# Token attention adds score products in place, its feed-forward starts further ahead, and causal attention begins one slot sooner

**Profile.** How to read it: one execution, slowest core, us unless ns; L and a number is a source line. 1 busy time by engine, 2 the same in 40 slices (tenths; PEclk the granted TensorE clock), 3 DMA queues, 4 the chain that set the end, 5 groups by cost and what they waited for, 6 DMA issues and landing times.

```text
span 593.1 us, 9242 instructions; the slowest of 8 cores (583.5 to 593.1 us)
## 1 busy us (share of the span) xinstructions
PE 483.9 (82%) x3418; PEld 412.3 (70%) x3418; DVE 436.6 (74%) x783; ACT 295.6 (50%) x535; POOL 174.5 (29%) x167
## 2 busy tenths in 40 slices
PE   2797999989699987687678759798488778998894
PEld 2786999879588986565468647687477645555793
DVE  3685889998656778998937876799857776664543
ACT  2462655546245865599946721000035356676531
POOL 0121203595500373633511159137002310000101
PEclk9998999989799998879888996999699899999998
DMA  8478321000001220112102110010001100200001
GB/s 236 150 190 229 107 77 54 2 14 15 27 1 31 71 86 13 62 63 64 62 14 68 41 67 1 27 55 27 1 4 43 55 8 20 80 1 1 1 2 36
DMA packets 12428, 31.23 MB, mean 53 GB/s; under 512 B 2400, under 2 KB 4832, under 8 KB 12000
## 3 DMA queue, kind: packets, MB, share of 16 engines
q1 hardware_dynamic: 10560, 25.27, 14.6%
q0 software_dynamic: 1536, 4.72, 2.2%
q10 hardware_dynamic: 288, 0.66, 0.4%
HBM read 27.75 MB, written 2.88 MB: 52 GB/s over the span
## 4 chain that ended last, share of the span: by engine, by line
PE 49%; DVE 28%; ACT 9%; issue 8%; DMA 3%; POOL 2%; DVEq 0%; POOLq 0%; SPq 0%; ACTq 0%
PE banks L849 9%; DVE all_lut_buffers L563 5%; PE banks L867 4%; PE banks L2335 4%; PE banks L2366 3%; PE banks L2252 3%; ACT a_probs L1535 3%; PE banks L1450 3%; PE banks L2313 2%; PE banks L1422 2%; PE banks L1833 2%; PE banks L1398 2%; PE banks L1371 2%; DVE a_big L1998 2%; DVE all_shared L1953 2%
## 5 line engine op out<-in xcount | busy, mean ns | idle before, releaser
L584 POOL TENSOR_SCALAR all_lut_bit<-all_lut_buffers 128x384 uint8<-128x384 bf16 (+1 forms) x36 | 43.5, 1208 | 110.3 <-DVE all_lut_buffers L563 75.1
L541 ACT ACTIVATE all_lut_buffers<-all_lut_low_bit,all_lut,all_lut_steps 128x384 f32<-128x384 bf16 x96 | 66.0, 704 | 6.7 <-DVE all_lut_buffers L563 6.7
L563 DVE COPY_PREDICATED all_lut_buffers<-all_lut_bit,all_lut_buffers 128x384 f32<-128x384 uint8 x84 | 66.4, 790 | 2.7 <-ACT all_lut_buffers L541 1.5
L709 POOL TENSOR_TENSOR all_rstd<-all_mean_var,all_eps 128x2 f32<-128x2 f32 x16 | 3.3, 208 | 200.8 <-DVE all_mean_var L699 195.8
L1535 ACT ACTIVATE a_probs<-banks 128x1024 f32<-128x1024 f32 (+1 forms) x48 | 45.8, 956 | 16.0 <-PE banks L1422 12.5
L1618 DVE TENSOR_REDUCE a_q_pad<-banks 128x4 f32<-128x1024 f32 x32 | 38.7, 1222 | 13.8 <-PE banks L1398 13.7
L849 PE MATMUL banks<-all_xT,f_act 128*128 128x256 f32 x280 | 45.6, 295 | 2.5 <-DVE all_xT L759 2.5
L849 PE MATMUL banks<-all_xT,f_mul 128*128 128x256 f32 x280 | 43.6, 287 | 0.0
L849 PEld LDWEIGHTS banks<-all_xT,f_act 128*128 128x128 f32 x280 | 38.6, 196 | 3.8 <-DVE all_xT L759 3.6
L1398 PE MATMUL banks<-a_kT,a_qT 128*128 128x512 f32 x96 | 36.0, 448 | 6.4 <-DVE a_q_pad L1616 5.7
L849 PEld LDWEIGHTS banks<-all_xT,f_mul 128*128 128x128 f32 x280 | 38.6, 195 | 0.0
(11 more groups left out here) (230 smaller groups left out, 1236.9 us busy)
## 6 DMA issues: line engine op xcount, KB each, us to landing
all_shared<-in_a_q SPq DMA_DIRECT2D x4, 512.0 KB, 10.6
a__26112_54<-in_a_out SPq DMA_DIRECT2D x3, 512.0 KB, 12.0
all_shared<-in_f_act SPq DMA_DIRECT2D x1, 1024.0 KB, 7.4
all_shared<-in_f_mul SPq DMA_DIRECT2D x1, 1024.0 KB, 10.1
all_shared<-in_f_down SPq DMA_DIRECT2D x1, 1024.0 KB, 13.1
a__26112_54<-in_f_act SPq DMA_DIRECT2D x2, 512.0 KB, 9.4
a__26112_54<-in_f_mul SPq DMA_DIRECT2D x2, 512.0 KB, 7.7
a__26112_54<-in_f_down SPq DMA_DIRECT2D x2, 512.0 KB, 4.1
```

The lines of the kernel that those rows point to most:

```text
L541: self.nc.scalar.activation(self.leaf(c, v), self.low_bit[:, c % 2], ACT.Identity, scale=self.steps[:, v:v + 1], bias=self.lut[:, 2 * v:2 ...
L563: dve.copy_predicated(to, self.bit[:, c % 2, 3 - bit], of).then_inc(self.merged, 1)
L584: pool.tensor_scalar(to, of, self.THRESHOLDS[k], None, ALU.is_ge).then_inc(self.compared, 1)
```

**Starting point.**

- time, median of 3 runs: 591.35 us (591.25 to 592.1)
- profiled execution, its own time: 594.87 us
- span of its slowest core (of 8: 583.5 to 593.1): 593.1 us
- busy: PE, DVE, ACT, POOL: 483.9 (82%), 436.6 (74%), 295.6 (50%), 174.5 us (29%)
- chain that ended last, by engine: PE 49%, DVE 28%, ACT 9%, issue 8%, DMA 3%, POOL 2%

**Reference program.**

```python
x = _layernorm(x + _L0_attn_ref(x, ...)); x = _layernorm(x + _L0_ffn_ref(x, ...))   # a0, f0 in the kernel
x = _layernorm(x + _L1_attn_ref(x, ...)); x = _layernorm(x + _L1_ffn_ref(x, ...))   # a1 (causal), f1
x = _layernorm(x + _L2_attn_ref(x, ...)); x = _layernorm(x + _L2_ffn_ref(x, ...))   # a2 (token), f2
x = _layernorm(x + _L3_attn_ref(x, ...)); x = _layernorm(x + _L3_ffn_ref(x, ...))   # a3, f3

def _L1_attn_ref(x, Wqkv, Wo):            # 16 heads of 16, interleaved rope, causal softmax over keys
    ...
    scores = jnp.einsum('bhqd,bhkd->bhqk', q, k) / math.sqrt(D)
    scores = jnp.where(causal, scores, -jnp.inf)
    attn = jax.nn.softmax(scores, axis=-1)
    op = jnp.einsum('bhqk,bhkd->bhqd', attn, v)
    return op.transpose(0, 2, 1, 3).reshape(B, S, E) @ Wo

def _L2_attn_ref(h_t, ...):               # attention among the 16 heads of one token
    cq, ckv = h_t @ Wc + bc, h_t @ Wckv + bckv
    q = concatenate([(cq @ Wcq + bcq), rope(cq @ Wqr + bqr)])    # 16 heads of 16 + 8
    k = concatenate([(ckv @ Wck + bck), rope(h_t @ Wkr + bkr)])
    v = ckv @ Wv + bv
    scores = jnp.einsum('bsid,bsjd->bsij', q, k) * SCALER        # i, j are heads
    attn = jax.nn.softmax(scores, axis=-1)
    return jnp.einsum('bsij,bsjd->bsid', attn, v).reshape(b, s, DKQV) @ Wo + bo

def _L2_ffn_ref(x, w1, w2, w3):           # ternary weights, 704 hidden
    return bitlinear(sigmoid(bitlinear(x, w1)) * bitlinear(x, w2), w3)
```

**Patch.** In a2 the reduction of four products into `some` is replaced by an addition of the last two products onto the two ahead of them, in place. TensorE takes 14 operands in place of 13 and waits for the addition ahead of operand 12 of 16. `prepare 0` (weights of f2) moves ahead of the second products of tile 1.

`normalise 0` moves ahead of the weighings of tile 2, and the first steps of f2 move with it: f2's `x_split 0`, `hidden 0`, `hidden 1` and `hidden 2` stand behind `first_weighted 2`, `other_weighted 2`, `first_weighted 3` and `gather 1`, and its `down 0` stands behind `values 3`.

For a1, `turn_x`, `x_split` and `sides 0` stand one `down` step earlier, `sides 1` stands ahead of the last `down`, and `split 0` ahead of `normalise 1`. For a3 `sides 1` moves ahead of the last `down` as well, and `split 0` likewise. The clearing of kT is done in two halves, the second behind `scores 0`.

```diff
@@ -1150,7 +1150,7 @@
         s, i = divmod(g, Q_TURNS)
         return ([("turn", ("k", s, i))] if i < K_TURNS else []) + [("turn", ("q", s, i))]
 
-    schedule = [("set_pads", 0), ("turn_x", 0), ("x_split", 0), ("sides", 0), ("sides", 1), ("v", 0), ("clear", 0), ("split", 0), ("split", 1), ("turn_x", 1), ("x_split", 1)]
+    schedule = [("set_pads", 0), ("turn_x", 0), ("x_split", 0), ("sides", 0), ("sides", 1), ("v", 0), ("clear", 0), ("clear", 1), ("split", 0), ("split", 1), ("turn_x", 1), ("x_split", 1)]
     second = {1: [("sides", 2)], 2: [("sides", 3), ("split", 2)], 3: [("v", 1), ("split", 3)]}
     for g in range(AHEAD):
         schedule += turns_of(g)
@@ -1518,8 +1518,8 @@
             if which != "k":
                 nc.scalar.copy(qT[:, s, 2 * i:2 * i + 2].rearrange("p b q -> p (b q)"), bank_of[k]).then_inc(turn_copied, 1)
                 return
-            if turn_count[k] == 1:
-                act.wait_ge(set_up, 4)
+            if K_TURNS * s + i in (0, K_RING // 2):
+                act.wait_ge(set_up, 4 + (K_TURNS * s + i) // (K_RING // 2))
             if K_TURNS * s + i >= K_RING:
                 act.wait_ge(scoresT_ready, PER_GROUP * (K_TURNS * s + i + 1 - K_RING))
             for j in range(0, PER_BLOCK, 2):
@@ -1585,8 +1585,8 @@
             if which != "k":
                 return
             dve.wait_ge(turned, turn_count[k])
-            if turn_count[k] == 1:
-                dve.wait_ge(set_up, 4)
+            if K_TURNS * s + i in (0, K_RING // 2):
+                dve.wait_ge(set_up, 4 + (K_TURNS * s + i) // (K_RING // 2))
             if K_TURNS * s + i >= K_RING:
                 dve.wait_ge(scoresT_ready, PER_GROUP * (K_TURNS * s + i + 1 - K_RING))
             for j in range(1, PER_BLOCK, 2):
@@ -1660,10 +1660,12 @@
             pool.memset(f32(q_pad).rearrange("p s t (h e) -> p (s t h) e", e=SLOT)[:, :, GUARD:SLOT], 0.0).then_inc(set_up, 1)
             pool.memset(v.rearrange("p s t h e -> p (s t h) e")[:, :, dims:QUAD], 1.0).then_inc(set_up, 1)
 
-        def clear_others(_):
-
-            pool.wait_ge(*handed_over[3])
-            pool.memset(f32(kT).rearrange("p r b j q -> p (r b j q)"), 0.0).then_inc(set_up, 1)
+        def clear_others(half):
+
+            if half == 0:
+                pool.wait_ge(*handed_over[3])
+            slots = slice(half * K_RING // 2, (half + 1) * K_RING // 2)
+            pool.memset(f32(kT)[:, slots].rearrange("p r b j q -> p (r b j q)"), 0.0).then_inc(set_up, 1)
 
         def sum_rotated(n):
 
@@ -1686,7 +1688,7 @@
 QKDIM = 24
 CHUNK = 8
 SCORE_RING = 3
-REDUCED = 4
+PAIRED = 2
 
 
 def token_stage(nc, m_, i, turned_x, norm, bank, handed_over, consts, heads, nope, rope, scale, w, split, kept, shared, big, beside=Beside()):
@@ -1709,13 +1711,13 @@
 
     schedule = [("set_up", 0), ("turn_x", 0), ("x_split", 0), ("latents", 0), ("bias_residual", 0), ("project", 0), ("rotate", 0),
                 ("first_products", 0), ("turn_x", 1), ("x_split", 1), ("other_products", 0), ("latents", 1), ("some", 0),
-                ("project", 1), ("rotate", 1), ("bias_residual", 1), ("first_products", 1), ("other_products", 1), ("some", 1),
-                ("scores", 0), ("prepare", 0), ("shift", 0), ("exp", 0), ("scores", 1), ("weigh", 0), ("shift", 1), ("exp", 1),
+                ("project", 1), ("rotate", 1), ("bias_residual", 1), ("first_products", 1), ("prepare", 0), ("other_products", 1), ("some", 1),
+                ("scores", 0), ("shift", 0), ("exp", 0), ("scores", 1), ("weigh", 0), ("shift", 1), ("exp", 1),
                 ("first_weighted", 0), ("other_weighted", 0), ("values", 0), ("weigh", 1), ("project", 2), ("first_weighted", 1), ("other_weighted", 1),
                 ("values", 1), ("prepare", 1), ("rotate", 2), ("first_products", 2), ("other_products", 2), ("some", 2), ("gather", 0), ("project", 3),
                 ("rotate", 3), ("first_products", 3), ("other_products", 3), ("some", 3), ("scores", 2), ("out", 0), ("scores", 3),
                 ("prepare", 2), ("shift", 2), ("exp", 2), ("weigh", 2), ("measure", 0), ("shift", 3), ("exp", 3), ("prepare", 3),
-                ("first_weighted", 2), ("other_weighted", 2), ("values", 2), ("weigh", 3), ("normalise", 0), ("first_weighted", 3),
+                ("normalise", 0), ("first_weighted", 2), ("other_weighted", 2), ("values", 2), ("weigh", 3), ("first_weighted", 3),
                 ("other_weighted", 3), ("values", 3), ("gather", 1), ("out", 1), ("measure", 1), ("normalise", 1)]
     lat = m_.sb("lat", [P, 2, SEQS, TOK], F32R)
     bias_rows = m_.sb("bias_rows", [P, 2 * TOK], F32R)
@@ -1727,7 +1729,6 @@
     score_prod = shared.take(SCORE_RING, CHUNK, WIDTH)
     value_prod = big.take(2, CHUNK, WIDTH)
     prod_rope = big.take(2, CHUNK, WIDTH)
-    some = m_.sb("some", [P, 2, WIDTH])
     neg_max = m_.sb("neg_max", [P, 2, heads])
     shifted = m_.sb("shifted", [P, 2, heads, heads])
     probs = m_.sb("probs", [P, 2, heads, heads])
@@ -1743,7 +1744,7 @@
     lat_ready, lat_hi, lat_lo = m_.sem("lat_ready"), m_.sem("lat_hi"), m_.sem("lat_lo")
     q_ready, kv_ready, q_copied = m_.sem("q_ready"), m_.sem("kv_ready"), m_.sem("q_copied")
     turned_parts, rotated_ready, rope_used = m_.sem("turned_parts"), m_.sem("rotated_ready"), m_.sem("rope_used")
-    score_made, score_used, some_ready, some_used = m_.sem("score_made"), m_.sem("score_used"), m_.sem("some_ready"), m_.sem("some_used")
+    score_made, score_used, paired = m_.sem("score_made"), m_.sem("score_used"), m_.sem("paired")
     rope_made, rope_ready = m_.sem("rope_made"), m_.sem("rope_ready")
     scores_ready, max_ready, shifted_ready, probs_ready = m_.sem("scores_ready"), m_.sem("max_ready"), m_.sem("shifted_ready"), m_.sem("probs_ready")
     summed, inverted, shares_ready = m_.sem("summed"), m_.sem("inverted"), m_.sem("shares_ready")
@@ -1826,16 +1827,15 @@
                 take(4 + n)
             bank = pS[n % 2][:, 0:WIDTH]
             for k in range(2):
-                own = range(CHUNK) if k == 0 else range(CHUNK - REDUCED)
 
                 pe.wait_ge(score_made, 2 * n + k + 1)
-                for d in own:
+                for d in range(CHUNK) if k == 0 else range(CHUNK - PAIRED):
+                    if k == 1 and d == CHUNK - 2 * PAIRED:
+
+                        pe.wait_ge(paired, n + 1)
                     last = pe.matmul(bank, consts["ident"], score_prod[:, (2 * n + k) % SCORE_RING, d], start=k == 0 and d == 0, stop=False,
                                      skip_group_check=True)
                 last.then_inc(score_used, 1)
-
-            pe.wait_ge(some_ready, n + 1)
-            pe.matmul(bank, consts["ident"], some[:, n % 2], start=False, stop=False, skip_group_check=True).then_inc(some_used, 1)
 
             pe.wait_ge(rope_ready, n + 1)
             for d in range(CHUNK // 2):
@@ -1947,7 +1947,6 @@
             q = q_plain[:, n % 2].rearrange("p h d -> p d h")
 
             wait(dve, score_used, 2, n, k + 1 - SCORE_RING)
-            wait(dve, some_ready, 1, n, 0)
             dims = slice(CHUNK * k, CHUNK * (k + 1))
             to = score_prod[:, (2 * n + k) % SCORE_RING].rearrange("p d (i j) -> p d i j", i=heads)
             dve.tensor_tensor(to, k_plain[:, dims].unsqueeze(2).to_broadcast([P, CHUNK, heads, heads]),
@@ -1957,9 +1956,9 @@
 
             dve.wait_ge(score_made, 2 * n + 2)
 
-            wait(dve, some_used, 1, n, -1)
-            dve.tensor_reduce(some[:, n % 2], score_prod[:, (2 * n + 1) % SCORE_RING, CHUNK - REDUCED:].rearrange("p d w -> p w d"), AX.X,
-                              ALU.add).then_inc(some_ready, 1)
+            slot = score_prod[:, (2 * n + 1) % SCORE_RING]
+            first = slot[:, CHUNK - 2 * PAIRED:CHUNK - PAIRED]
+            dve.tensor_tensor(first, first, slot[:, CHUNK - PAIRED:], ALU.add).then_inc(paired, 1)
 
         def shift(n):
 
@@ -2596,14 +2595,15 @@
 HADAMARD_SCALE = 64.0
 
 
-def into_heads(order, ffn, count, heads):
-
-
-    bring(order, heads, [("set_pads", 0), ("turn_x", 0)], (ffn, "down", count - 4))
-    bring(order, heads, [("x_split", 0)], (ffn, "down", count - 3))
-    bring(order, heads, [("clear", 0)], (heads, "x_split", 0))
-    bring(order, heads, [("sides", 0)], (ffn, "down", count - 2))
-    bring(order, heads, [("sides", 1), ("v", 0)], (ffn, "measure", 1))
+def into_heads(order, ffn, count, heads, ahead):
+
+
+    bring(order, heads, [("set_pads", 0), ("turn_x", 0)], (ffn, "down", count - 4 - ahead))
+    bring(order, heads, [("x_split", 0), ("clear", 0)], (ffn, "down", count - 3 - ahead))
+    bring(order, heads, [("sides", 0)], (ffn, "down", count - 2 - ahead))
+    bring(order, heads, [("sides", 1)], (ffn, "down", count - 2) if ahead else (heads, "sides", 0))
+    bring(order, heads, [("v", 0), ("split", 0)], (ffn, "measure", 1))
+    bring(order, heads, [("clear", 1)], (heads, "scores", 0))
 
 
 def from_heads(order, heads, ffn, turning, splitting, opening):
@@ -2882,7 +2882,7 @@
```

(13 more changed lines are left out.)

**After the run.** New time over old: 1.0093, so slower.

The kernel became slower. The median was 597.79 us beside 592.1 us for the kernel before on the same chip, a ratio of 1.0093 with a 95% interval of 1.0062 to 1.0124. The prediction was 587.0 us, with a range of 584.6 to 590.0 us. In some executions one half of the chip runs at a lower clock (629.87 us in one of five of the changed kernel); the medians here are over all executions, and the ratios, mean spans and mean clocks leave those out. The profiled execution took 597.79 us, with core spans of 592.2 to 596.0 us.

What follows compares the result with a forecast made beforehand. The prediction took VectorE to bound the token attention, with TensorE perhaps holding the first two tiles. Its terms, 3.9 + 0.6 + 0.5 - 0.6 = 4.4 us gained, gave 587.0 us, range 584.6 to 590.0.

Steps and rivals of the forecast that it cites:

- The price of the addition: Token attention a2: addition 0.68 us against reduction 1.99 us, 5.2 us of VectorE saved over four tiles, 3.9 us counted.
- One more operand on TensorE: Token attention a2: one more matmul a tile goes to a waiting TensorE, which may hold the chain in the first two tiles.
- The prediction's own path to a slower kernel: Scores, not products, hold the softmax; projections delay normalisations by the full 1.40 and 1.14 us: about 593.0 us; slower 0.06.
- The order of the last weighings: End of a2: VectorE no longer waits for the feed-forward's first turning between the last two weighings; 0.6 us gained.
- Causal attention: Low halves made before the normalisation take most of 1.14 us; the 1.40 us projection costs some back; 0.5 us gained.
- The last attention: Second projection, 1.14 us, delays the last down and the normalisation; the earlier split gives back half; 0.6 us lost.

**Why the prediction was wrong.**

The prediction was 587.0 us, 4.4 us less than before, and the kernel became slower by 0.93%, with a mean span of 593.1 us in place of 588.5 us. The main cause is the token attention a2: its stage, from the last statistics of f1 to its own, took 94.4 us in place of 90.1 us, where the prediction saved 4.5 us in it (3.9 us by the addition in place, 0.6 us by the new order of the last weighings). Two parts of the change do this. With the additions alone on the kernel before the stage took 91.4 us, with the new order of the last weighings alone 91.6 us, and taking either back from the changed kernel gave 91.5 us. By the time of the kernel the new order is the dearer: alone it made the kernel slower by 0.31% (0.13 to 0.49%), while the additions alone made no measurable difference (ratio 0.9986, 0.9963 to 1.0009). The mean spans say the same: 2.2 us more with the order alone, 1.5 us with the new beginnings of the head attentions a1 and a3 alone, 0.5 us with the additions alone.

**The price of the addition.** The prediction counted 0.68 us for an addition in place of a reduction of 1.99 us, 5.2 us in four tiles and 3.9 us of them on the path. This is the step that failed most. The additions took 1.02, 1.22, 2.15 and 2.97 us (medians of the cores), 1.84 us on average, so that VectorE saved 0.5 us in all. The price was read from an instruction that GpSimd did not hold up. In the token attention GpSimd multiplies beside VectorE, and in all four tiles, on all eight cores, the addition ended 0.55 us behind the end of the GpSimd instruction under way. With GpSimd's products cut to one head in sixteen in the last two tiles their additions took 0.69 us, and the first two stayed as they were. This agrees with the Trainium skill, "SBUF — State Buffer", section "Who interferes with whom": a VectorE instruction with two SBUF inputs contends with a GpSimd instruction that reads SBUF, and a `tensor_reduce` never does on trn2. The reduction took 1.95 to 1.99 us at all four tiles (medians of the cores), which agrees too.

The trace before held the warning. Two instructions of the same line and shape, one beside GpSimd's addition and one elsewhere, and that addition:

```profile
392.63 1.02 DVE L456 SCALAR_TENSOR_TENSOR f_mul<-all_lut_buffers,all_halves 128x768 fp32r<-128x768 f32 x1
...
409.21 2.98 DVE L456 SCALAR_TENSOR_TENSOR f_mul<-all_lut_buffers,all_halves 128x768 fp32r<-128x768 f32 x1
```

```profile
408.84 2.54 POOL L2067 TENSOR_TENSOR a_big<-a_big 128x1024 f32<-128x1024 f32 x1
```

A group's mean of 2.00 us for this line hid one of 1.02 and one of 2.98 us. As the reduction ended, that instruction took the wait; with the addition in its place the wait moved one instruction ahead, and nothing was won: the two weights' instructions behind the last tile took 3.8 us before and 3.7 us after, and the addition ahead of them 2.97 us in place of 1.99 us. In the last two tiles VectorE holds the chain, and there this is the loss: with the additions alone the softmax of the third tile began 2.3 us later in its stage than before, of which 0.9 us had arisen in the first two tiles. The stage ended 1.3 us later.

**One more operand on TensorE.** The prediction gave the fourteenth operand to a TensorE that waits. In tiles 0 and 1 it does not wait; this is TensorE of the kernel before there:

```profile
362.18 7.86 PE L1833 MATMUL banks<-all_shared,all_ident 128*128 128x256 f32 x24
369.87 0.59 PE L1838 MATMUL banks<-a_some,all_ident 128*128 128x256 f32 x2
370.31 1.89 PE L1842 MATMUL banks<-a_big,all_ident 128*128 128x256 f32 x8
372.03 5.34 PE L1833 MATMUL banks<-all_shared,all_ident 128*128 128x256 f32 x24
377.21 0.59 PE L1838 MATMUL banks<-a_some,all_ident 128*128 128x256 f32 x2
377.64 1.89 PE L1842 MATMUL banks<-a_big,all_ident 128*128 128x256 f32 x8
```

Six groups follow one another without idle time for 17.3 us, and at full clock 24 matmuls of 12 operands take 5.34 us, 0.45 us an operand. With the additions alone the softmax of the second tile (`shift 1`) began 0.9 us later than before, although VectorE's additions were shorter than its reductions in most cores there. So the first half lost where some of the 3.9 us was counted as won. The prediction's own path to a slower kernel, that the scores and not the products hold the softmax, is what these two tiles show; its price of about 593.0 us does not follow from its terms, as 1.40 and 1.14 us on 591.35 us make 593.9 us, or 593.3 us with the 0.6 us of the new order taken off.

**The order of the last weighings.** The prediction expected 0.6 us, since VectorE would no longer wait for the feed-forward's turning. It overlooked that `first_weighted 3` writes over products that `values 2` must have turned, and that `values 2` now stands on TensorE behind `hidden 0`, which took 2.1 us at half the clock, where `hidden 1` behind it took 1.2 us. In the changed kernel VectorE waited 1.57 us there. With this order alone the distance from `first_weighted 2` to `first_weighted 3` grew from 6.2 us to 8.1 us; with the additions alone it stayed at 6.2 us. The order alone cost 1.5 us in a2. In f2 it cost 2.2 us more, as six of eight cores took 25.5 us for it and the other two 23.2 us; the granted clock there was 0.87 in a core of the first kind and 1.00 in one of the second. Ahead of that stretch TensorE had waited 2.40 us, and 0.67 us in the kernel before, since its filling had been used up earlier. But it waited as long in the two cores whose clock stayed at 1.00, so this wait alone does not bring the lower clock, and what does stays open.

**Causal attention.** The prediction won 0.5 us and weighed a loss by the projection ahead of the last `down` against it. The loss came, 0.4 us in f0, and the gain did not: a1 took 92.1 us with this part alone and 91.8 us before, less than the 1 us by which its cores differ in one kernel. With the low halves made ahead of it (`split 0`), the normalisation behind f0's last statistics began 3.0 us behind them in place of 1.1 us.

**The last attention.** A loss of 0.6 us was forecast, and f2 grew by 0.9 us and a3 by 0.2 us with this part alone. The direction and the cause, the second projection ahead of the last `down`, were right. The term was too small because the early `split 0` did not give half back: on the slowest core of the changed kernel it waited 2.15 us for the high part and held up `normalise 1`, which began 2.0 us behind the statistics in place of 1.1 us (medians of the cores).

**What is left.** The additions alone (1.3 us) and the new order alone (1.5 us) add up to 2.8 us in a2, and the stage lost 4.3 us. In the changed kernel three cores took 92.7 to 92.8 us for it and five 94.4 to 94.6 us. One of the five and one of the three, 7 us at the same place among the last weighings (sums by engine, then granted clock, DMA share and GB/s):

```profile
427.00:434.00 7.00, 5.97 (x47) 5.73 (x45) 4.62 (x4) 0.68 (x2) 0.00 (x0) 0.89 0.00 0
```

```profile
426.00:433.00 7.00, 5.28 (x48) 5.04 (x47) 4.88 (x4) 0.68 (x2) 0.00 (x0) 1.00 0.00 0
```

The clock is 0.89 in the first and 1.00 in the second. The turning of tile 2's products on the same two cores:

```profile
424.75 5.51 PE L1859 MATMUL banks<-all_ident,a_big 128*128 128x128 f32 x32
```

```profile
422.87 4.40 PE L1859 MATMUL banks<-all_ident,a_big 128*128 128x128 f32 x32
```

In the three cores a2 lost 2.7 us, what the two parts make. The five lost 1.7 us more, and 1.1 us of that is this turning, TensorE at 1.2 GHz in place of 2.4 GHz for longer. But the three paid later: their f2 took 25.3 to 25.4 us, and that of the five 24.1 to 24.7 us. The same two cores over 24 us from about the end of a2 on:

```profile
441.00:465.00 24.00, 17.74 (x130) 15.86 (x128) 16.16 (x44) 8.59 (x25) 7.34 (x10) 1.00 0.12 29
```

```profile
440.00:464.00 24.00, 19.57 (x134) 18.06 (x134) 15.87 (x43) 8.16 (x23) 6.43 (x8) 0.93 0.10 29
```

So the lower clock moved from one stage to the next, and a2 and f2 together took 118.1 to 119.1 us on every core, 5.0 us more than before (118.5 and 113.5 us, medians). Both together took 117.1 us with the new order alone, 114.8 us with the additions alone and 114.4 us with the new beginnings of a1 and a3 alone.

It is shown that the clock was lower and in which stretches, and not what made it fall in one core and not in another. The Trainium skill, "TensorE: Matmul & The Clock Gate", section "HAM oscillation — how this bites in real kernels", says that waits between groups of matmuls put TensorE back to its slow clock. The wait of 7.9 us ahead of the slow stretch at the last weighings agrees with that; the kernel before waited there too, 9.2 us, and in the changed kernel both cores waited 7.9 us, so the wait does not tell them apart.

Why a part taken back showed in its stage and not in the time is explained only in part. With the weighings' order or the reduction taken back, a2 took 2.9 us less in the profiled execution, but the mean span over all compared executions fell by 0.3 and 0.4 us. The mean granted clock went from 0.9345 to 0.9327 and 0.9330 there. By an estimate from these figures, 0.0018 of the clock over 593 us is 2.1 us more at the lower of its two levels, which costs 1.1 us at most. With the reduction back the profiled execution was also quicker than its kernel's others, with a mean span of 590.4 us beside 592.8 us over all. The rest stays open.

By the slowest core the three parts alone add up to 0.25% and the whole to 0.93%, and the intervals, 0.2% to 0.3% wide on either side, do not quite bridge that. The kernel before itself took 592.6 us beside the kernels with a part taken back and 594.0 us beside the single parts, with the same mean span of 588.5 us. The slowest of eight cores is therefore the worse measure here: by the mean span the parts make 4.2 us and the whole 4.6 us.

**What to carry to other kernels.**

Price a VectorE instruction beside what GpSimd does at that moment: an addition of two SBUF operands that takes 0.69 us alone took up to 2.97 us behind a GpSimd product, while a reduction of one operand kept its 1.95 to 1.99 us. Before moving work ahead into an idle stretch of TensorE, ask what stands behind it in the queue, whether the clock is low there, and what will fill the wait that it used to fill. Read a group's spread and not its mean, and compare stage by stage over all cores, since the slowest core can hide a stage's gain of 3 us. Then add the stages behind it and look at further executions: what one stage gains by the clock the next can lose, as a2 and f2 did here.

**What the runs showed of the hardware.**

A VectorE instruction held up by GpSimd ended a fixed time behind the end of the GpSimd instruction, somewhat less than its own free length: 0.55 us for the addition in place (0.69 us free), 0.42 us for the tensor-scalar from float32 to bfloat16 (0.61 us free), 0.82 us for the scalar-tensor-tensor (1.02 us free), the same on all cores. So the addition took up to 2.3 us longer than free and the tensor-scalar 2.1 us. GpSimd's own addition lengthened little: in the first, third and fourth tile it took 2.37, 2.36 and 2.54 us beside the reductions and 2.69, 2.69 and 2.68 us beside the additions.

Eight cores with the same instructions differed by up to 1.9 us in one stage (a2 of the changed kernel, 92.7 to 94.6 us). In a3 with the weighings' order taken back one core took 97.8 us and another 100.8 us, at a granted clock of 0.89 and 0.74 over its first 30 us. A difference of one or two microseconds in one stage can therefore be the clock's alone.
